# A graph layer with 368 instead of 332 edge tiles taken through ranked units, and regular one-hots of 64 columns

**Trace summary.** One profiled execution on the slowest core, in us unless ns is written; L12 is line 12 of the kernel. 1 busy time (PEld: TensorE's weight loads), 2 busy tenths in 40 slices (PEclk: granted clock), 3 DMA queues, 4 the chain that ended last, 5 costly groups with the idle time before them and its releaser, 6 DMA issues.

```text
span 1671.2 us, 45769 instructions
## 1 busy us (share of the span) xinstructions
PE 1266.1 (76%) x12304; PEld 1095.7 (66%) x12305; DVE 1296.6 (78%) x6314; ACT 791.3 (47%) x2648; POOL 1201.6 (72%) x1260
## 2 busy tenths in 40 slices
PE   7747888766777666665789788788888788788884
PEld 6635555544455555555688787787778787787783
DVE  7889998888888887876567777687777677777776
ACT  5633233322223232223466666566666556566663
POOL 4277777777777777777777777777777777777770
PEclk9979889899888888887899999999999989899996
DMA  7675555555555555555666666676666666667662
GB/s 187 205 209 154 153 153 156 152 149 149 151 150 151 151 150 151 151 150 152 186 206 202 184 196 197 182 205 191 186 204 190 201 183 196 194 187 204 184 201 51
DMA packets 218610, 290.63 MB, mean 174 GB/s; under 512 B 45658, under 2 KB 165806, under 8 KB 218258
## 3 DMA queue, kind: packets, MB, share of 16 engines
q0 software_dynamic: 59328, 162.08, 34.2%
q1 hardware_dynamic: 158132, 126.30, 26.8%
q10 hardware_dynamic: 992, 0.33, 0.1%
HBM read 272.29 MB, written 15.64 MB: 172 GB/s over the span
## 4 chain that ended last, share of the span: by engine, by line
POOL 46%; issue 20%; DVE 11%; DMA 10%; PE 8%; SPq 1%; ACT 1%; DVEq 1%; POOLq 1%; ACTq 0%
POOL region L908 46%; DMA parts<-slot_rows 5%; DMA region<-node_table,idx_stage 3%; PE psum L568 3%; PE psum L543 2%; DMA idx_stage<-src_idx 1%; DVE relu_dot L553 1%; DVE psum L548 1%; DVE onehotT L527 1%; DVE parts L585 1%; PE psum L598 0%; SPq L731 0%; DVEq L1587 0%; DVE parts L584 0%; PE psum L630 0%
## 5 line engine op out<-in xcount | busy, mean ns | idle before, releaser
L908 POOL DMA_INDIRECT region<-node_table,idx_stage x1236 | 1182.2, 956 | 408.9 <-issue 401.2
L568 PE MATMUL psum<-weighted,region 128*128 128x128 f32 x2488 | 387.7, 305 | 0.6 <-DVE aggrT L572 0.6
L543 PE MATMUL psum<-b_window,onehotT 128*128 128x128 bf16 x3708 | 288.6, 234 | 114.7 <-DVE onehotT L527 114.3
L558 ACT ACTIVATE weight<-score,be_bc 128x4 f32<-128x4 f32 x310 | 92.0, 297 | 579.7 <-DVE relu_dot L553 578.9
L562 ACT ACTIVATE weighted<-psum,weight 128x128 f32<-128x128 bf16 x1240 | 353.5, 368 | 16.2 <-PE psum L531 3.6
L568 PEld LDWEIGHTS psum<-weighted,region 128*128 128x128 f32 x2488 | 343.1, 214 | 0.7 <-ACT weighted L562 0.7
L543 PEld LDWEIGHTS psum<-b_window,onehotT 128*128 128x128 bf16 x3708 | 243.1, 105 | 131.6 <-issue 107.8
L553 DVE SCALAR_TENSOR_TENSOR relu_dot<-psum,we_bc 128x128 bf16<-128x128 f32 x1240 | 286.4, 287 | 12.4 <-DVE psum L548 1.3
L548 DVE TENSOR_TENSOR psum<-psum,region 128x512 f32<-128x512 f32 x310 | 213.6, 689 | 73.4 <-SPq L756 73.0
L590 PE MATMUL psum<-parts 128*128 128x500 bf16 (+2 forms) x340 | 111.3, 388 | 122.7 <-DVE parts L585 112.2
L598 PE MATMUL psum<-parts 128*128 128x256 bf16 x1176 | 199.7, 280 | 1.9 <-ACT weighted L562 1.8
(11 more groups left out here) (193 smaller groups left out, 1637.9 us busy)
## 6 DMA issues: line engine op xcount, KB each, us to landing
node_bc<-node_rows SPq DMA_DIRECT2D x312, 128.0 KB
b_window<-b_table SPq DMA_DIRECT2D x312, 96.0 KB
parts<-slot_rows SPq DMA_DIRECT2D x50, 512.0 KB
region<-node_table,idx_stage POOLq DMA_INDIRECT x1236
parts<-node_table SPq DMA_DIRECT2D x50, 128.0 KB
b_table<-parts SPq DMA_DIRECT2D x7, 672.0 KB, 5.8
node_table<-h_all SPq DMA_DIRECT2D x7, 448.0 KB, 3.2
node_table<-aggrT SPq DMA_DIRECT2D x7, 448.0 KB, 3.8
```

Of the source, the lines that this page charges most:

```text
L543: last = eng.matmul(ps_z[i][:, t, :], onehotT[:, i, t, :], b_window[:, window, k, :], start=(k == 0), stop=(k == 2))
L568: last = eng.matmul(ps_sum, ring[:, slot * TILES + t, D:2 * D], weighted[:, i, t, :], start=(t == 0), stop=(t == TILES - 1))
L908: pool.indirect_dma_start(out=ring[:, k * TILES + t, :], out_offset=None, in_=table[:, :], in_offset=bass.IndirectOffsetOnAxis(ap=idx_stag ...
```

**Starting point.**

| | before |
|---|---|
| timed, median of three | 1675.4 us |
| profiled execution, its own time | 1673.16 us |
| its span | 1671.2 us |
| PE / DVE / ACT / POOL busy | 76% / 78% / 47% / 72% |
| chain that ended last | POOL 46%, issue 20%, DVE 11%, DMA 10%, PE 8% |
| indirect gathers | 1236 |
| regular groups | 309: 136 ranking, 8 between, 165 with units |

**Reference program.**

```python
h = relu(ln(x @ W1 + b1, g1, bt1))
h_src = h[src]
ef = concatenate([h_src, h[dst]], axis=1)
w = sigmoid(relu(ef @ We1 + be1) @ We2 + be2)[:, 0]
aggr = segment_sum(w[:, None] * h_src, dst, num_segments=n)
gate = sigmoid(concatenate([h, aggr], axis=-1) @ Wg + bg)
h_new = gate * aggr + (1.0 - gate) * h
out = layernorm(x + ln(h_new, g2, bt2))
```

**Modification.** Of the third window 72 tiles instead of 36 are ranked, so 368 tiles go through units and 300 regular groups are left. A unit has nine slot tiles (5, 2, 2) in five steps, the last of one tile; each unit takes three or four groups (the first two steps share one). A ranking round of 20 tiles has seven groups, with the second batch begun at the fourth. 19 rounds make 133 ranking groups, then 8 between and 159 with units. Regular one-hots are over 64 node columns; two pieces of b stand at partitions 0 to 63, the third at partitions 64 to 127 beside the first, and the destination one-hot is repeated there, so that two matmuls replace three. The loops over rounds on VectorE and TensorE are written out.

```diff
-    CAPS = (5, 2, 1)
-    TILES_OF = (216, 80, 36)
+    NEAR = P // 2
+    CAPS = (5, 2, 2)
+    TILES_OF = (216, 80, 72)
+    ROUND_GROUPS = 7
+    BATCH_GROUP = (0, 3)
...
-    FIRST_UNIT_GROUP = (SORT_ROUNDS + 1) * SLOTS
+    SORT_GROUPS = SORT_ROUNDS * ROUND_GROUPS
+    FIRST_UNIT_GROUP = SORT_GROUPS + SLOTS
...
+                for steps_of in (((0, 1), (2,), (3,), (4,)), ((0, 1), (2,), (3, 4)))[doubled - 1]:
+                    yield g, tuple(HALVES * u + m for m in steps_of)
...
         def nodes_onehotT(eng, i, window):
-            return eng.tensor_scalar(onehotT[:, i, :, :].rearrange("p t n -> p (t n)"), node_bc[:, window, :], lane0[:, 0:1], None, ALU.is_equal)
+            return eng.tensor_scalar(onehotT[:, i, :, :].rearrange("p t n -> p (t n)"), node_bc[:, window, :], lane_near[:, 0:1], None, ALU.is_equal)
...
             for t in range(TILES):
-                for k in range(3):
-                    last = eng.matmul(ps_z[i][:, t, :], onehotT[:, i, t, :], b_window[:, window, k, :], start=(k == 0), stop=(k == 2))
+                eng.matmul(ps_z[i][:, t, :], onehotT[:, i, t, :], b_window[:, window, 0, :], start=True, stop=False)
+                last = eng.matmul(ps_z[i][:, t, :], onehotT[:, i, t, :], b_window[:, window, 1, :], start=False, stop=True)
...
-                last = eng.activation(weighted[:, i, t, :], of[:, t, :], ACT.Copy, scale=weight[:, i, t:t + 1])
+                last = eng.activation(weighted[:, i, t, :], of[:, t, 0:NEAR], ACT.Copy, scale=weight[:, i, t:t + 1])
...
-            return eng.tensor_tensor(aggrT[:, ds(first, P)], aggrT[:, ds(first, P)], ps_sum, ALU.add)
+            return eng.tensor_tensor(aggrT[:, ds(first, NEAR)], aggrT[:, ds(first, NEAR)], ps_sum, ALU.add)
...
+            def near_b(first, window, loaded):
+                of_near = b_table[ds(first, NEAR), :].rearrange("p (k f) -> p k f", k=3)
+                sp.dma_start(b_window[0:NEAR, window, :, :], of_near[:, 0:2, :]).then_inc(loaded, 16)
+                sp.dma_start(b_window[NEAR:P, window, 0, :], of_near[:, 2, :]).then_inc(loaded, 16)
...
-                sp.dma_start(b_window[:, window, :, :], b_table[ds(first, P), :].rearrange("p (k f) -> p k f", k=3)).then_inc(b_loaded[window], 16)
+                near_b(first, window, b_loaded[window])
...
+            for g in range(SORT_GROUPS):
+                rnd, o = divmod(g, ROUND_GROUPS)
+                c = sum(rnd >= first for first in FIRST_ROUND) - 1
...
+                        b, turn = 2 * rnd + j, o - BATCH_GROUP[j]
+                        if turn == 0:
+                            batch_onehot(j, b + 1, lambda n: TREE_STEPS * b + n, b * BATCH)
+                        if turn == 2:
+                            batch_places(c, j, b + 1, lambda n: RANK_STEPS * b + n, b * BATCH)
+                        if turn in (2, 3):
...
+                                place_tile(dve, c, i, j, t, b * BATCH + t).then_inc(tile_set, 1)
...
-                if s % HALVES == 3 and s // HALVES + 2 < UNITS:
-                    load_unit(s // HALVES + 2)
+                for s in steps_of:
+                    u = s // HALVES + 2
+                    if s % HALVES == 3 and u < UNITS:
+                        load_unit(u)
```

More of the change, by code:

```diff
@@ L58, in gnn_layer @@
     WINDOWS = 4
+    NEAR = P // 2
+    NEARS = BLOCKS * P // NEAR
     B_AHEAD = 3
@@ L103, in gnn_layer @@
     assert REST_N <= STEP and all(n <= 4 for b, n in REST_BLOCKS)
-    assert HALVES == 4 and max(PART_TILES) <= P and UNITS % max(PARTS_OF) == 0 and sum(PARTS_OF) == 4
-    assert 0 <= DOUBLE_GROUPS < BLOCKS - 1 and FIRST_PAIR_GROUP >= FIRST_UNIT_GROUP + 4
+    assert HALVES == 5 and max(PART_TILES) <= P and UNITS % max(PARTS_OF) == 0 and sum(PARTS_OF) == 4
+    assert BLOCKS - 1 <= DOUBLE_GROUPS <= 2 * (BLOCKS - 1) and FIRST_PAIR_GROUP >= FIRST_UNIT_GROUP + 4
     ctx = ExitStack()
@@ L152, in gnn_layer @@
         b_f = xT
-        parts = sb("parts", [P, B_STEPS * STEP * 3 * D // 2])
-        b_parts = parts[:, :].bitcast(bf16).rearrange("p (s t k f) -> p s t k f", s=B_STEPS, t=STEP, k=3)
+        PIECES = 3
+        ROW = UNIT_TILES * P
+        AFTER = 2 * ROW
+        BLOCK = AFTER + 8 * D + ROW
+        B_WORDS = B_STEPS * STEP * 3 * D // 2
+        parts = sb("parts", [P, max(B_WORDS, BLOCK + 4 * D + 2 * PIECES * D)])
+        b_parts = parts[:, 0:B_WORDS].bitcast(bf16).rearrange("p (s t k f) -> p s t k f", s=B_STEPS, t=STEP, k=3)
         xT_flat = xT[:, :, :].rearrange("p i w -> p (i w)")
@@ L207, in gnn_layer @@
         rest_norm = norm_words(REST_N + 2)
-        assert BATCH == 10 and RANKS + 3 * CHUNK_TILES <= 2 * W and RANKS + 2 * BATCH * BLOCKS <= 2 * W
-        PIECES = 3
-        ROW = UNIT_TILES * P
+        assert BATCH == 10 and RANKS + 2 * CHUNK_TILES <= 2 * W and RANKS + 2 * BATCH * BLOCKS <= 2 * W
         onehot_row = carve(parts, 0, [2, 2, ROW], bf16)
@@ L489, in windows_of, with place_of, windows_at_group @@
         def windows_of(r):
-            return [(r * 2 + j + 1) * 32 for j in range(2)]
+            return [(r * 2 + j + 1) * 48 for j in range(2)]
         def windows_at(eng, r, base):
-            return [eng.snap(r * 64 + (base * 2 + j + 1) * 32, min_val=32, max_val=64 * EDGE_ROUNDS) for j in range(2)]
+            return [eng.snap(r * 96 + (base * 2 + j + 1) * 48, min_val=48, max_val=96 * EDGE_ROUNDS) for j in range(2)]
         def absolute(g):
             return g + LEAD
+        def place_of(g):
+            return g // SLOTS, 0, g % SLOTS, counts_of(g // SLOTS)
+        def windows_at_group(g):
+            return windows_of(g // SLOTS)
         def unit_groups():
@@ L505, in unit_groups, with tiles_of @@
                 doubled = u * DOUBLE_GROUPS // (BLOCKS - 1) - (u - 1) * DOUBLE_GROUPS // (BLOCKS - 1)
-                for m in range(doubled, HALVES):
-                    yield g, HALVES * u + m, doubled and m == 1
+                for steps_of in (((0, 1), (2,), (3,), (4,)), ((0, 1), (2,), (3, 4)))[doubled - 1]:
+                    yield g, tuple(HALVES * u + m for m in steps_of)
                     g += 1
+        def tiles_of(m):
+            return range(2 * m, min(2 * m + 2, UNIT_TILES))
         def pair_stage(g):
@@ L520, in spread_onehot @@
         def spread_onehot(eng, g_local, out_onehot):
-            return eng.tensor_tensor(out_onehot, iota.unsqueeze(1).to_broadcast([P, TILES, P]),
-                                     g_local.unsqueeze(2).to_broadcast([P, TILES, P]), ALU.is_equal)
+            for half in range(2):
+                last = eng.tensor_tensor(out_onehot[:, :, half * NEAR:(half + 1) * NEAR], iota[:, 0:NEAR].unsqueeze(1).to_broadcast([P, TILES, NEAR]),
+                                         g_local.unsqueeze(2).to_broadcast([P, TILES, NEAR]), ALU.is_equal)
+            return last
         def nodes_onehotT(eng, i, window):
-            return eng.tensor_scalar(onehotT[:, i, :, :].rearrange("p t n -> p (t n)"), node_bc[:, window, :], lane0[:, 0:1], None, ALU.is_equal)
+            return eng.tensor_scalar(onehotT[:, i, :, :].rearrange("p t n -> p (t n)"), node_bc[:, window, :], lane_near[:, 0:1], None, ALU.is_equal)
         def transpose_onehotT(eng, i):
@@ L590, in fill_slots, with gather_unit, score_unit @@
             return eng.matmul(ps_slots[c], at_slot[:, i, :], at_tile[:, i, 0:2 * SLOT_TILES[c]], start=False, stop=True, skip_group_check=True)
-        def gather_unit(eng, u2, m):
-            for t in range(2):
-                tile = 2 * m + t
+        def gather_unit(eng, u2, m, q):
+            for t, tile in enumerate(tiles_of(m)):
                 c = slice(tile * P, (tile + 1) * P)
                 for k in range(PIECES):
-                    eng.matmul(ps_unit[m % 2][:, t, :], onehot_row[:, u2, 0, c], block_parts[:, u2, k, :], start=(k == 0), stop=False)
+                    eng.matmul(ps_unit[q][:, t, :], onehot_row[:, u2, 0, c], block_parts[:, u2, k, :], start=(k == 0), stop=False)
                 for k in range(3):
-                    last = eng.matmul(ps_unit[m % 2][:, t, 0:D], onehot_row[:, u2, 1, c], chunk_window[:, chunk_of(tile), k, :], start=False, stop=(k == 2))
+                    last = eng.matmul(ps_unit[q][:, t, 0:D], onehot_row[:, u2, 1, c], chunk_window[:, chunk_of(tile), k, :], start=False, stop=(k == 2))
             return last
-        def score_unit(eng, q):
-            for t in range(2):
+        def score_unit(eng, m, q):
+            for t in range(len(tiles_of(m))):
                 last = eng.scalar_tensor_tensor(unit_dot[:, q, t, :], ps_unit[q][:, t, 0:D], 0.0, we2_bc[:, :], ALU.max, ALU.mult,
@@ L608, in score_unit, with h_of_unit, weigh_unit @@
             return last
[L610 to L616, removed]
+        def h_of_unit(eng, m, q):
+            n = len(tiles_of(m))
+            return eng.activation(h_edge[:, q, 0:n, :], ps_unit[q][:, 0:n, D:2 * D], ACT.Copy)
+        def weigh_unit(eng, m, q):
+            for t in range(len(tiles_of(m))):
```

(140 more changed lines are left out.)

116 lines of the change are left out of this document (47 added, 69 removed).

**Outcome.** Change in run time: +6.4%.

The changed kernel takes 1782.7 us, median of four runs (1776.69 to 1786.7), against 1675.3 us, median of four runs: the ratio is 1.0636, interval 1.0595 to 1.0678, so it is 107 us slower. The profiled execution spans 1784.9 us against 1671.2 us.

The account below looks back on a forecast made before the run. GpSimd's issue of indirect gathers was taken as the bound: 36 fewer at 1.257 us take off 45.3 us, less 2 to 4 us in the ranking and about 4 us in the units, giving 1637 us, range 1626 to 1662.

Parts of the forecast that it names:

- 36 gathers less: Whole kernel: nine groups fewer remove 36 gathers at 1.257 us, 45.3 us, if the other engines keep up.
- The step that failed: Unit stage: VectorE gets no relief like TensorE's; about 4 us was allowed for its lag.
- a wait of 120 us: Unit stage: VectorE waited 120.0 us for slot rows, loaded behind an earlier group's gather; part was called slack.
- six groups less: Unit stage: 159 groups replace 165, at 5.03 us of gathers per group.
- Another reading: Whole kernel: the engines behind GpSimd were said to be at 70 to 88%.
- The rival that was named: Unit stage: the unit loop already paces groups; a ninth tile stretches 17.2 us units by a twentieth; 1701 us, chance slower 0.07.
- more than pays for the ninth tile: Unit stage: TensorE does a third less spreading and half the summed columns, outweighing the added tile.
- three ranking groups: Ranking: rounds of 20 tiles take seven groups, about 35.2 us instead of 40.2; the slower case gives back 15 us.
- 2 to 4 us of loss: Ranking: VectorE needs about 34 of 35.2 us per round, a narrow fit; 2 to 4 us was allowed.

**Why the prediction was wrong.**

The prediction was 1637 us, range 1626 to 1662: 36 gathers less at 1.257 us each, 45 us, if the rest kept up with GpSimd. It came out at 1783 us, because the rest did not keep up.

**Main cause.** In the unit stage the load of the next unit's slot rows closes a ring that GpSimd has no part in: VectorE makes two one-hots from a single buffer, TensorE works through two more groups, SyncE waits for their sums, issues three window loads and then the load, which takes about 6 us to land. In the kernel before, two turns read from its chain took 16.4 and 18.5 us, level with the 17.3 us that the gathers of a unit needed, so the ring cost almost nothing. After the change a unit averages 19.3 us, while its gathers need 16.7 us (3.31 groups at 5.03 us). Turns at the full clock took 18.1 us, so the ring passed the gathers even there; most turns had a lower clock and took 20.1 us. The units took 946.6 us instead of 832.6 us. With that one load issued one group earlier and all else of the change kept, the kernel took 1641.2 us; with it issued in the same group but ahead of the three window loads, 1643.1 us. The same earlier load in the kernel before moved it by only 0.2%.

**The step that failed: the rest of the unit stage was to keep up with GpSimd for 4 us, because part of a wait of 120 us was taken for slack.** The prediction saw VectorE wait 120.0 us for slot rows and only 4.9 us for gathers between 800 and 1620 us, called part of it slack, and allowed 4 us. The stage came out 114.0 us longer, where six groups less (30 us) minus those 4 us had been counted on. How much slack the ring behind that wait had was never worked out: two of its turns, read from the chain of the kernel before, took 16.4 and 18.5 us against 17.3 us of gathers, so there was next to none. The two waits together were the warning: VectorE hardly ever caught up with the gathers, although GpSimd set the pace. In the kernel before with the early load it waits 105.6 us for gathers in 700 us and 2.1 us for slot rows; that is what real slack looks like. (Another reading was loose but bore nothing: of the engines behind GpSimd only TensorE and VectorE were at 72 to 88%, ScalarE was at 30 and 61%.)

**The rival that was named, but undersized.** The prediction named the unit loop as the way to 1701 us at a chance of 0.07, with a twentieth more per unit: 18.1 us. It measured 19.3 us. It counted only the ninth tile. The 64 columns add a third window load to SyncE's list (0.48 and 0.47 us for the two loads of b instead of 0.34 us for one), and from the end of the sums to the load of slot rows it takes 2.6 us instead of 1.7 us in the median turn. Alone, with 332 tiles, the 64 columns made the kernel slower: 1705.0 us. There the turns at the full clock took 15.4 us, still less than the gathers' 17.3 us, and those at a lower clock 19.0 us; so only the latter passed the gathers. The ninth tile alone, with 128 columns, gave 1725.3 us in a single run.

**TensorE "more than pays for the ninth tile": not at the clock that it got.** In one turn read from the trace TensorE stood for 4 us while the load landed, and then ran at 0.50 of its clock, 1.2 GHz, for 9 us: three matmuls took 0.64 us instead of 0.33 us. So a longer ring can slow TensorE, which lengthens the ring. From 900 to 1600 us the grant was 0.87 in the changed kernel and 0.96 with the load issued early, for the same instructions. Nor is the low clock the sole cause: with the ninth tile and 128 columns the grant was 0.93 and the units still took 18.2 us. And the halved columns of the sums saved TensorE little: the eight matmuls of a group take 0.91 us in the chain with 64 columns and took 0.96 us with 128. The Trainium skill, page "TensorE: Matmul & The Clock Gate", section "HAM oscillation — how this bites in real kernels", tells of a loop whose load wait in each turn puts TensorE back to the lower clock, so that each turn starts slow; this trace agrees, with 1.00 before that wait and 0.50 behind it.

**The gathers: right, but short.** GpSimd's 1.257 us per gather held (541.0 us for 428 of them in the ranking, 1.264 us each). With the load early, and so the ring out of the way, the change is worth 34 us, not 45. The unit stage then gave 28.6 of its 30 us (804.0 us against 832.6 us from first to last one-hot). Of the 15 us of three ranking groups little came, where 2 to 4 us of loss were allowed. VectorE's wait for gathers there fell from 53.7 to 6.4 us, so VectorE and GpSimd were about level. GpSimd's first gather came at 75.7 us instead of 73.5 us, and up to 820 us it waited 11.8 us for index loads and free slots instead of 3.2 us. The first unit began at 799.8 us, as before (801.4 us), and at 794.2 us with the load early.

The Trainium skill, page "DMA: Bandwidth & Descriptors", section "Rules for kernel authors", advises to issue a DMA early and to wait for it late. The runs agree: the early place of this load is worth 141 us.

**What to carry to other kernels.**

When one engine paces a loop, don't ask only whether the others are busy enough: look for rings that it has no part in (buffer free, load issued, load landed, work done, buffer free), follow one turn of each in the chain, and compare its length with the pace after the change. Here the sign was a wait on such a load of 120.0 us beside a wait of 4.9 us on the pacing engine's gathers: the ring was about to take over. Within an engine that issues DMAs in order, put the load with the longest way to its user ahead of those that are needed groups later.

**What was not expected of the hardware.**

The clock is in the ring. In the turn that was read, a stall of 4 us was followed by 9 us at 0.50 of the clock, and over the whole unit stage turns at the full clock took 18.1 us, those at a lower one 20.1 us. So a small stall in each turn can cost more than itself. Elsewhere the low clock did not touch the pacing engine: from 500 to 760 us, while ranks were built, the grant was 0.65 after the change and 0.84 before, and GpSimd's busy time was 197.54 us and 197.24 us.
